# First expert loads from an early row, ahead of the slot table, in a fused embedding, attention and mixture-of-experts kernel

**Profile.** How to read it: one execution, slowest core, us unless ns; L and a number is a source line. 1 busy time by engine, 2 the same in 40 slices (tenths; PEclk the granted TensorE clock), 3 DMA queues, 4 the chain that set the end, 5 groups by cost and what they waited for, 6 DMA issues and landing times.

```text
span 267.4 us, 5977 instructions
## 1 busy us (share of the span) xinstructions
PE 235.9 (88%) x1485; PEld 162.7 (61%) x1485; DVE 215.8 (81%) x743; ACT 140.0 (52%) x306; POOL 130.9 (49%) x129
## 2 busy tenths in 40 slices
PE   7989979999999999999799897679999999999200
PEld 3744435555656464755456442679999999999100
DVE  4596778988999999959737785369999999999892
ACT  1023686888787979887864300235454454544000
POOL 4544656565578751706164773015454454545400
PEclk9999999999999999999999999799999999999855
DMA  6557664727973310242525278234454544447598
GB/s 211 190 164 186 173 143 107 191 43 192 303 81 96 59 61 1 82 78 72 90 79 88 75 190 210 73 91 127 103 129 127 149 123 117 139 134 240 184 335 288
DMA packets 27290, 36.93 MB, mean 138 GB/s; under 512 B 3892, under 2 KB 23865, under 8 KB 26748
## 3 DMA queue, kind: packets, MB, share of 16 engines
q1 hardware_dynamic: 16108, 18.83, 25.1%
q0 software_dynamic: 7152, 13.94, 21.6%
q10 hardware_dynamic: 4000, 3.81, 4.3%
HBM read 24.06 MB, written 13.42 MB: 140 GB/s over the span
## 4 chain that ended last, share of the span: by engine, by line
PE 73%; issue 6%; DVE 6%; POOL 5%; DMA 4%; ACT 2%; SPq 2%; DVEq 0%; POOLq 0%
PE ps L708 8%; PE ps L528 7%; PE ps L530 7%; PE ps L529 7%; PE ps L582 6%; PE ps L584 5%; PE ps L599 5%; PE ps L679 5%; PE ps L725 4%; POOL x_rows L479 4%; PE ps L538 3%; PE ps L796 3%; PE ps L817 3%; PE ps L551 3%; DVE h L1474 3%
## 5 line engine op out<-in xcount | busy, mean ns | idle before, releaser
L510 POOL DMA_INDIRECT y_rows<-yd,to_row x39 | 38.8, 994 | 50.1 <-DVE yd L1466 46.2
L479 POOL DMA_INDIRECT x_rows<-rows,dest x32 | 32.6, 1019 | 27.4 <-DVE dest L1267 19.3
L874 ACT ACTIVATE prob<-ps,rn 128x512 f32<-128x512 f32 x64 | 38.7, 686 | 7.3 <-PE ps L584 7.3
L725 PE MATMUL ps<-blank 128*128 128x512 f32 x66 | 33.0, 637 | 1.4 <-DVE blank L1043 1.4
L861 ACT ACTIVATE xT_hi<-ps 128x256 fp32r<-128x256 f32 x39 | 14.9, 385 | 32.4 <-PE ps L796 32.0
L1013 ACT ACTIVATE yT_hi<-ps 128x256 fp32r<-128x256 f32 x39 | 15.0, 385 | 24.2 <-PE ps L817 24.2
L528 PE MATMUL ps<-w_hi,xT_hi 128*128 x78 | 26.2, 336 | 0.8 <-DVE xT_lo L1424 0.8
L528 PE MATMUL ps<-w_hi,yT_hi 128*128 x78 | 25.2, 322 | 0.2
L418 POOL DMA_INDIRECT h<-w_word,widx x16 | 21.9, 1371 | 6.8 <-issue 3.7
L445 POOL TENSOR_TENSOR rstd<-var_e,half 128x2 f32<-128x2 f32 x16 | 12.2, 761 | 26.0 <-DVE var_e L1075 25.8
L1424 DVE TENSOR_TENSOR xT_lo<-ps,xT_hi 128x256 fp32r<-128x256 f32 x39 | 16.5, 425 | 9.4 <-ACT xT_hi L861 7.3
(11 more groups left out here) (171 smaller groups left out, 584.6 us busy)
## 6 DMA issues: line engine op xcount, KB each, us to landing
qst<-x_rows SPq DMA_DIRECT2D x39, 129.0 KB
w_lo<-w SPq DMA_DIRECT2D x4, 1024.0 KB, 5.5
biases<-b SPq DMA_DIRECT2D x2, 1024.0 KB, 7.6
w_lo<-w POOLq DMA_DIRECT2D x4, 512.0 KB, 5.7
prob<-y_rows SPq DMA_DIRECT2D x4, 512.0 KB, 4.8
later<-y_rows SPq DMA_DIRECT2D x8, 256.0 KB, 6.2
out<-h ACTq DMA_DIRECT2D x8, 256.0 KB, 4.3
h<-w_pos SPq DMA_DIRECT2D x2, 512.0 KB, 3.8
```

Of the source, the lines that this page charges most:

```text
L479: nc.gpsimd.indirect_dma_start(out=x_rows, out_offset=bass.IndirectOffsetOnAxis(ap=dest[:, t, k:k + 1], axis=0), in_=rows[:, t % (2 * RBUF ...
L510: nc.gpsimd.indirect_dma_start(out=y_rows, out_offset=bass.IndirectOffsetOnAxis(ap=to_row[:, t:t + 1], axis=0), in_=slot_y[:, n, :], in_of ...
L725: nc.tensor.matmul(bank(ZERO_BANK), blank[:, 0:P], blank[:], start=True, stop=True)
L874: nc.scalar.activation(prob[:, a, g, :], bank(S_BANK + g), ACT.Exp, scale=rn[:, p % 2, c:c + 1]).then_inc(probs_ready[a], 1)
```

**Timings so far.**

| what | value |
|---|---|
| time, median of 3 | 270.61 us (269.9 to 270.82) |
| the profiled execution | 269.3 us, span 267.4 us |
| busy share of the span | PE 88%, DVE 81%, ACT 52%, POOL 49% |
| 160 to 169.5 us | PE 5.99 us busy of 9.50, DVE 4.37, DMA share 0.77, PE clock 1.00 |
| 169.5 to 178 us | PE 6.50 us busy of 8.50, DVE 4.17, DMA share 0.18, PE clock 0.80 |
| 200 to 247 us | PE 46.87 us busy of 47.00, DVE 43.96, POOL 24.18 |
| transposes of slots 5, 6, 7 start | 179.13, 181.10, 182.97 us |

**Task.**

```python
def _L0_ffn_ref(x, W_gate, b_gate, W1, b1, W2, b2):
    B, T, d = x.shape
    xf = x.reshape(-1, d)
    scores = xf @ W_gate + b_gate
    topk_val, topk_idx = jax.lax.top_k(scores, TOP_K)
    onehot = jax.nn.one_hot(topk_idx, N_EXPERTS, dtype=xf.dtype)
    w = jnp.einsum('nk,nke->ne', topk_val, onehot)
    h = jax.nn.relu(jnp.einsum('nd,edh->neh', xf, W1) + b1)
    y = jnp.einsum('neh,ehd->ned', h, W2) + b2
    out = jnp.einsum('ned,ne->nd', y, w)
    return out.reshape(B, T, d)
# h = embedding; h = h + attention(layernorm(h)); h = h + _L0_ffn_ref(layernorm(h), ...)
```

**Change tried.**

- Two values are made right behind the argmax, `first_row` and `first_col`: the row in `x_rows` and the weight column of the expert that is served first. SyncE loads slots 0 to 2 from `first_row` as soon as the scatters of pairs 0 to 5 have landed, ahead of the slot table; TensorE and VectorE take `first_col` for these slots.
- All eight padding writes are issued by SyncE, behind these three loads; before, SyncE and ScalarE issued four each.
- TensorE waits for the slot table in iteration 0 of the expert loop instead of ahead of it; 5 blank products stand behind the totals instead of 9.
- VectorE makes the low parts of slots 0 and 1 and the first biased rows directly behind the table's last step; the result rows of slots 0 to 2 are made without a code.
- Slots 3 and 4 are loaded together behind the last scatter. The three steps of the ring counts move into VectorE's iteration 1, and SyncE reads one count behind each odd slot from 5 to 19, where it read all eight ahead of slot 4.

```diff
@@ -38,7 +38,7 @@
...
-LAST_STEPS = 7
+FIRST_STEPS, LAST_STEPS = 6, 9
...
         last_8 = sb("last_8", [P, 1])
+        first_row = sb("first_row", [P, 1], I32)
+        first_col = sb("first_col", [P, 1], I32)
...
-        def write_padding(eng, first, end):
...
-                pad_row[0:1, first:end], engines=[eng.engine], min_val=0, max_val=EXPERTS * CAP - P,
+                pad_row[0:1, :], engines=[eng.engine], min_val=0, max_val=EXPERTS * CAP - P,
                 skip_runtime_bounds_check_because="an expert has between none and all of the tokens")
             for at in ends:
                 eng.dma_start(x_rows[bass.ds(at, P), :], pad_rows[:]).then_inc(padding_written, 16)
+        def first_column(engine):
+            _, values = nc.values_load_multi_w_load_instructions(
+                first_col[0:1, 0:1], engines=[engine], min_val=0, max_val=(EXPERTS - 1) * D,
+                skip_runtime_bounds_check_because="an expert's number is below their count")
+            return values[0]
...
@@ -359,14 +367,21 @@
             sp.wait_ge(filled, 4)
             sp.dma_start(x_rows[EXPERTS * CAP:, :].rearrange("(n p) c -> p n c", p=P),
                          bc(pad_rows[:], SPARE, 1)).then_inc(padding_written, 16)
-            write_padding(sp, 0, 4)
+            def load_slot(row, n):
+                sp.dma_start(slot_x[:, n, :], x_rows[bass.ds(row, P), :]).then_inc(slot_in[n], 16)
+            sp.wait_ge(last_steps, FIRST_STEPS)
+            row = sp.value_load(first_row[0:1, 0:1], min_val=0, max_val=(EXPERTS - 1) * CAP)
+            for n in range(RBUF):
+                sp.wait_ge(rows_sent[n], 16 * 2 * TOPK * len(range(n, COUNTED, RBUF)))
+            for s in range(FULL):
+                load_slot(row + s * P, s)
+            write_padding(sp)
             sp.wait_ge(table_steps, TABLE_STEPS)
             def slot_at(s):
...
-            def load_slot(row, n):
-                sp.dma_start(slot_x[:, n, :], x_rows[bass.ds(row, P), :]).then_inc(slot_in[n], 16)
...
             def next_slot(s, n):
                 row = slot_at(s)
@@ -374,21 +389,24 @@
                 sp.wait_ge(to_row_ready, s - XBUF + 1)
                 load_slot(row, n)
-            first_rows = [slot_at(s) for s in range(FULL)]
-            for n in range(RBUF):
-                sp.wait_ge(rows_sent[n], 16 * 2 * TOPK * len(range(n, COUNTED, RBUF)))
-            for s in range(FULL):
-                load_slot(first_rows[s], s)
-            first_rows += [slot_at(s) for s in range(FULL, XBUF)]
+            next_rows = [slot_at(s) for s in range(FULL, FULL + 2)]
             sp.wait_ge(padding_written, 16 * (EXPERTS + 1))
             for n in range(RBUF):
                 sp.wait_ge(rows_sent[n], 16 * 2 * TOPK * (PAIRS // RBUF))
-            for s in range(FULL, XBUF):
-                load_slot(first_rows[s], s)
-            sp.wait_ge(ring_steps, RING_STEPS)
-            sent = [sp.value_load(ring_wait[0:1, c:c + 1], min_val=16, max_val=16 * RINGS) for c in range(2 * YBUF)]
+            for s in range(FULL, FULL + 2):
+                if s >= XBUF:
+                    sp.wait_ge(slot_transposed, s - XBUF + 1)
+                    sp.wait_ge(to_row_ready, s - XBUF + 1)
+                load_slot(next_rows[s - FULL], s % XBUF)
             whole = SLOTS - SLOTS % XBUF
-            with sp.Fori(XBUF, whole, XBUF) as s:
+            sent = []
+            for s in range(FULL + 2, 5 * XBUF):
+                next_slot(s, s % XBUF)
+                if s % 2 == 1:
+                    sp.wait_ge(ring_steps, RING_STEPS)
+                    c = len(sent)
+                    sent.append(sp.value_load(ring_wait[0:1, c:c + 1], min_val=16, max_val=16 * RINGS))
+            with sp.Fori(5 * XBUF, whole, XBUF) as s:
                 for n in range(XBUF):
                     next_slot(s + n, n)
             for s in range(whole, SLOTS):
@@ -761,6 +779,9 @@
                     zeros(3)
                 if i >= PAIRS:
                     zeros(2)
+                if i - 3 == PAIRS - 1:
+                    pe.wait_ge(last_steps, FIRST_STEPS)
+                    first = first_column(mybir.EngineType.PE)
                 if live(i - 3):
                     before(i - 3)
...
-            zeros(9)
+            zeros(5)
...
@@ -822,6 +844,7 @@
                 pe.wait_ge(hidden_high_ready, s + 1)
                 pe.wait_ge(hidden_low_ready, s + 1)
                 if s == 0:
+                    pe.wait_ge(totals_copied, 1)
...
-            pe.wait_ge(table_steps, TABLE_STEPS)
             pe.wait_ge(expert_weights_cut, 8)
             column = SlotValues(nc, slot_col, mybir.EngineType.PE, (EXPERTS - 1) * D)
-            column.fetch(0, AHEAD)
             for s in range(-2, SLOTS + 1):
                 if s + 2 < SLOTS:
                     slot_transposes(s + 2, s % 2, (s + 2) % XBUF)
                 if 0 <= s + 1 < SLOTS:
-                    up(s + 1, (s + 1) % 2, column(s + 1))
+                    up(s + 1, (s + 1) % 2, column(s + 1) if s + 1 >= FULL else first)
+                if s == 0:
+                    pe.wait_ge(table_steps, TABLE_STEPS)
+                    column.fetch(FULL, FULL + AHEAD)
                 if 0 <= s < SLOTS:
                     hidden_transposes(s, s % 2)
                 if s >= 1:
-                    down(s - 1, (s - 1) % 2, column(s - 1))
-                if s >= -1:
+                    down(s - 1, (s - 1) % 2, column(s - 1) if s - 1 >= FULL else first)
+                if s >= FULL - 1:
                     column.fetch(s + 1 + AHEAD, s + 2 + AHEAD)
...
-            write_padding(act, 4, EXPERTS)
...
             for s in range(2):
                 rows_high(s, s, reused=False)
-            act.wait_ge(code_steps, 1)
-            for s in range(2):
-                codes(s)
             for s in range(SLOTS):
                 if s + 2 < SLOTS:
                     rows_high(s + 2, s % 2)
                 hidden_high(s, s % 2, reused=s >= 2)
-                if s + 2 < SLOTS:
+                if s == 1:
+                    act.wait_ge(code_steps, 1)
+                if FULL <= s + 2 < SLOTS:
                     codes(s + 2)
...
@@ -1274,8 +1296,10 @@
                 dve.wait_ge(last_steps, 3)
                 V.tensor_copy(last_e[:], big_i[:, 0:1]).then_inc(last_steps, 1)
                 dve.wait_ge(last_steps, 4)
+                V.tensor_scalar(first_row[:], last_e[:], float(CAP), None, ALU.mult).then_inc(last_steps, 1)
+                V.tensor_scalar(first_col[:], last_e[:], float(D), None, ALU.mult).then_inc(last_steps, 1)
                 V.tensor_scalar(last_8[:], last_e[:], -float(EXPERTS), None, ALU.add).then_inc(last_steps, 1)
-                dve.wait_ge(last_steps, 5)
+                dve.wait_ge(last_steps, 7)
                 V.tensor_scalar(spare_0[:], last_8[:], -float(CAP), -float(FULL * P), ALU.mult, ALU.add).then_inc(last_steps, 1)
                 V.tensor_scalar(not_last[:], cf[:, C_EID:C_EID + EXPERTS], last_e[:], None,
...
+                if i - 4 == PAIRS - 1:
+                    dve.wait_ge(last_steps, FIRST_STEPS)
+                    first = first_column(mybir.EngineType.DVE)
                 if live(i - 4):
                     places(i - 4)
...
+            def slot_lo(dst, n, hi, done):
+                V.tensor_tensor(dst, ps[:, n, 0:D].rearrange("p (k t) -> p k t", k=KC), hi.bitcast(F32),
+                                ALU.subtract).then_inc(done, 1)
...
+            def rows_low(m):
...
+                dve.wait_ge(slot_high_ready, m + 1)
+                if m >= 2:
+                    dve.wait_ge(up_ready, m - 1)
+                slot_lo(xT_lo[:, :, m % 2, :], m % 2, xT_hi[:, :, m % 2, :], slot_low_ready)
+            def hidden_rows(m, col):
...
+                dve.wait_ge(up_ready, m + 1)
+                if m >= 2:
+                    dve.wait_ge(hidden_transposed, m - 1)
+                V.tensor_tensor(hid[:, m % 2, :], ps[:, 2 + m % 2, 0:D], b1_f[:, bass.ds(col, D)],
+                                ALU.add).then_inc(hidden_ready, 1)
...
+            def result_rows(m):
+                n = m % TBUF
+                if m < FULL:
+                    V.tensor_scalar(to_row[:, n:n + 1], slot_x[:, m % XBUF, D:D + 1], 1.0, None,
+                                    ALU.add).then_inc(to_row_ready, 1)
+                else:
+                    dve.wait_ge(code_ready, m - FULL + 1)
+                    V.scalar_tensor_tensor(to_row[:, n:n + 1], code[:, m:m + 1], code_0[:, m:m + 1],
+                                           slot_x[:, m % XBUF, D:D + 1], ALU.not_equal, ALU.add).then_inc(to_row_ready, 1)
...
+            def hidden_low(s):
...
+            def slot_out(m, col):
...
             V.tensor_reduce(bounds[:, 1:2], all_tiles[:], AX_X, ALU.add).then_inc(table_steps, 1)
+            dve.wait_ge(biases_in, 32)
             tri = cf[:, C_TRI:C_TRI + EXPERTS * EXPERTS].rearrange("p (a b) -> p a b", a=EXPERTS)
...
+            rows_low(0)
```

(63 more changed lines are left out.)

**Outcome.** New time over old: 0.9873, so faster.

| what | before | after |
|---|---|---|
| time, first comparison | 270.33 us (269.9 to 270.82) | 266.82 us (266.33 to 267.44) |
| ratio, 95% interval | | 0.9873 [0.9834, 0.9912] |
| time, second comparison | 270.33 us | 268.09 us, ratio 0.9925 [0.9898, 0.9953] |
| profiled span | 267.4 us | 264.5 us |
| transposes of slot 3, 4, 6 start | 173.43, 177.14, 181.10 us | 170.49, 173.67, 178.68 us |

What follows compares the result with a forecast made beforehand. Around 160 to 180 us the expert stage waits for rows from memory, then TensorE bounds it. Slot 4's 4.0 us less 1.5 at slot 6 gives 2.5; 270.6 - 2.5 is 268.1, predicted 268.0 us, range 266.2 to 270.0.

Steps and rivals of the forecast that it cites:

- The early start does not last: Expert stage start: first product near 164 instead of 170, but slot 3 near 171.0 instead of 173.43, only 2.4 us gained.
- Slot 4 near 173, at a steady 1.9 us a slot: Slot 4, loaded right behind slot 3, is no stall: taken up near 173, 4 us ahead of 177.14.
- Slot 6's stall, some 1.5 us given back: Slot 6's load waits for the first ring count, landing near 178.6 where TensorE wants it at 177.
- From there bound by TensorE, so that the gain reaches the end: Expert stage after slot 6: TensorE bounds it, so the 2.5 us gained is expected to last to the end.
- The strongest way to the other side: Padding writes on SyncE with early loads delay scatters and slot 3 by 5 us or more: about 272 us; slower 0.07.

**Why the prediction was right.**

The forecast was 268.0 us, 2.6 us under the 270.6 before, by way of slot 6 being taken up 2.5 us earlier. Measured were 266.82 and, in a second comparison, 268.09 us: 3.5 and 2.2 us gained.

**The main cause.** Between the attention stage and the steady part of the expert stage TensorE waited for rows of slot 0, then of slot 4. In the changed kernel the first three slots are loaded and partly multiplied before the last scatter has landed, and the loads of slots 3 and 4 leave right behind it, at 168.32 and 169.34. Before, slot 4's load left at 174.66, behind 4.9 us of count reads that began at 168.79. TensorE takes up slot 4 at 173.67 instead of 177.14 us, slot 6 at 178.68 instead of 181.10 and the last slot at 240.34 instead of 242.89; the profiled span is shorter by 2.9 us. Both halves are needed. With the early loads and all eight counts read ahead of slot 4's load the kernel took 269.54 us against 270.33 (ratio 0.9968 [0.9935, 1.0002]), where the changed kernel took 268.09 in the same comparison: slot 4 comes at 176.59. With the late counts and the first loads behind the table it took 269.85 against 270.09 (0.9987 [0.9964, 1.001]): slot 4's stall is gone, slot 6 has one of 1.02 us, and lies 12.19 us behind slot 0 against 12.67 before. The halves are tied together by a buffer. Slot 4 is loaded into that of slot 0, and only when VectorE has made slot 0's result rows: these were ready at 172.32 before, at 173.45 with late counts alone (slot 4's load left at 173.66), and at 165.65 in the changed kernel. The forecast put the whole delay of slot 4's load on the reads; without them it could have left only near 172.5 in the kernel before (an estimate: 172.32 and the 0.2 us between rows and load seen with late counts alone), so there the reads cost about 2 us of their 4.9.

What the smaller parts of the change do in the changed kernel, 5 blank products instead of 9 and all padding on SyncE, was not measured separately.

**The early start does not last: right.** The first product was put near 164 and came at 164.04. The 5.95 us won there shrink to 2.94 at slot 3, since its load waits for the last scatter, which landed in this trace when it did before (168.05 against 168.18). The forecast said 171.0 for slot 3; it was 170.49, for the most part as the load took 2.12 us and not the 2.44 that was read off slot 4's before. The Trainium skill, DMA: Bandwidth & Descriptors, "Anatomy of one DMA — SWDGE (gpsimd) path", gives a fit for GpSimd's path of 2.0 us plus bytes at 436 GB/s; for these 132 KB it gives an estimate of 2.3 us, close to the 2.1 to 2.4 us of SyncE's loads behind the last scatter. Beside scatters and padding writes they took longer: 3.7 us for slot 0's in the changed kernel, 2.98 with late counts alone.

**Slot 4 near 173, at a steady 1.9 us a slot: missed by 0.7 us.** Slots 3 and 4 stand 3.18 us apart. The forecast took the steady distance, though TensorE had just waited 4.33 us; it ran at half clock (0.50 from 170 to 173 us), which costs 1.3 us here: with blank products in that wait the distance was 1.87 us. Slot 3's earlier arrival hid part of it.

**Slot 6's stall, some 1.5 us given back: right.** Its load waits for the first ring count, which VectorE makes behind slot 0's result. The count was put near 175 without a working and was there at 175.11; the load was put at 176.2 and its arrival at 178.6, it left at 176.45 and was taken up at 178.68. That it is so close is in part luck: slot 3 came 0.5 us early, and the half clock, which the forecast left out, held slot 0's result back. The wait was 1.11 us and the distance to slot 5 3.13 us instead of 1.88, so 1.25 us were given back. With the counts made ahead of the expert loop that distance was 1.85 us and the wait was gone.

**From there bound by TensorE, so that the gain reaches the end: right in the first trace only.** There 2.42 us at slot 6 are 2.55 at the last slot. In the trace of the second comparison 1.12 us at slot 6 are 0.35 at the last slot and 1.0 us of span; what took the rest is open.

**The strongest way to the other side did not come, but it is near.** All eight padding writes on SyncE were feared to hold slot 3 up by 5 us. In the changed kernel the last scatter ended the wait ahead of slot 3's load; in the run with the counts read ahead of slot 4 again a padding write did, at 168.79 us, 0.2 us behind the last scatter of that run.

**What the size hangs on.** The medians of the two comparisons differ by 1.3 us, and so do their traces up to slot 6: the last scatter landed at 168.05 in one and at 169.33 in the other, with slots 3 and 6 later by 1.25 and 1.30 us. The forecast took the landing of the kernel before, 168.2. The first trace met that; in the second trace and in the five runs with parts moved or added slot 3's load left between 168.98 and 170.12, not at 168.32. Whether the change itself delays the scatter or runs just differ is open, as the kernel before was profiled once. So it is in part luck that the forecast, 2.6 us, lies in the middle between the two gains.

**What to carry to other kernels.**

Work that is started ahead of a barrier is worth only what is left when the next piece of work, which still needs the barrier, comes up: follow the chain to the third or fourth piece, not to the first. When one engine issues loads and reads scalars too, look at what its reads stand ahead of, and at what those loads wait for besides: here a buffer. Spread over later loads the reads held up only slot 6, and with their counts made early enough none; a read must not wait for a value that is made behind the work it feeds. Two halves of a change may each be worth little (0.8 and 0.2 us here, neither clear of noise) and together more than their sum (2.2 to 3.5): an early start without quick following loads only waited later, and late counts without the early start still left slot 4's load waiting for slot 0's buffer and moved the stall two slots on.

**What the runs showed of the hardware that was not expected.**

TensorE's granted clock has two levels in these rows, 1.00 and 0.50 (2.4 and 1.2 GHz). Windows of the changed kernel, then of the kernel before, then of the kernel with blank products in the wait. The columns are: stretch in us, its length, busy us of PE, PEld (TensorE's weight loads), DVE, ACT and POOL with their instructions, granted clock, DMA share, GB/s.

```profile
168.00:170.00 2.00, 0.00 (x0) 0.00 (x0) 0.00 (x0) 0.00 (x0) 0.00 (x0) 0.97 0.23 63
170.00:173.00 3.00, 2.51 (x12) 2.51 (x13) 0.91 (x3) 0.46 (x2) 0.00 (x0) 0.50 0.37 93
174.00:176.00 2.00, 2.00 (x19) 2.00 (x18) 1.93 (x8) 0.99 (x4) 0.78 (x1) 1.00 0.00 0
```

```profile
170.00:173.00 3.00, 3.00 (x14) 3.00 (x15) 1.05 (x4) 0.38 (x1) 0.00 (x0) 0.50 0.02 6
```

```profile
168.00:170.00 2.00, 2.00 (x6) 0.87 (x5) 0.00 (x0) 0.00 (x0) 0.00 (x0) 1.00 0.02 4
170.00:173.00 3.00, 3.00 (x8) 1.33 (x7) 0.00 (x0) 0.00 (x0) 0.00 (x0) 1.00 0.44 110
```

After a wait of 4.33 us the clock was at half and back by 174. After 5.07 us of waiting, with the counts made early, it was 0.50 from 171 to 175. With a second wait of 1.81 us in between, early loads and all counts read ahead of slot 4, it was 0.50 for the whole of 171 to 180, with TensorE busy for 7.09 of those 9 us. The Trainium skill, TensorE: Matmul & The Clock Gate, "HAM oscillation — how this bites in real kernels", tells of a kernel whose product tiles each started cold behind a wait for a transfer. The traces agree for these waits. Behind the wait of 1.11 us for slot 6 the clock stayed at 1.00, and in the kernel before, behind 3.17 us of waiting for slot 0, the transposes started at 168.43 at 1.00, and the clock fell near 170, behind them and a further wait of 0.83 us. So a wait can cost more than its length: 1.3 us on top of 4.33 here.

The kernel before has its stretch at half clock too, 170 to 173 us as in the changed kernel. There TensorE next waited 1.52 us for slot 4, whose load hung on SyncE's reads, so by these rows the half clock cost nothing more; in the changed kernel it lies on the way to slot 6. The clock thus does not explain the gain, it takes from it.

A read of a scalar from memory on the chip into a register of SyncE took about 0.6 us: eight of them and a few small steps filled 168.79 to 173.70 us in the kernel before.
